# One step of a chunked recurrence dealt anew on all engines, with value products that stream 64 columns

### Which function is being tuned?

```python
q, k, v = blockwise 4x4 products of silu(conv(x_m)), silu(conv(x_m)), x_m
ig, fg = gates from [q, k, v];  lc = cumsum(log_sigmoid(fg))
logD = where(tril, lc[i] - lc[j] + ig[j], -inf);  m = max(logD);  D = exp(logD - m)
Cmat = (q @ k.T) * D
norm = maximum(abs(Cmat.sum(-1)), exp(-m))
h_cell = Cmat / (norm + EPS) @ v
out = ((layernorm(h_cell) * norm_w + skip * x_act) * silu(z)) @ W_down.T
x = x + out                                     # layer 1 on _gn(x)
t = t + causal_softmax_pool(_ln_t(t))           # e = tanh(t fc_w + fc_b) @ score_w
t = t + moe_top2(_ln_t(t))                      # route, 8 experts, gelu
```

### Which lines change?

The two calls `head` and `values`, one of each for every head, are dealt anew: `head` is split in `exponents` and `scores`, and the step now has the scores of heads (0,1), (2,3), (4,5), (6,7) at four places, with the exponents of the pair up to a slot ahead, and the values of a pair next to each other. The order of nearly all other calls changes on TensorE, ScalarE, VectorE, GpSimd and in the ring; functions that did both halves f = 0, 1 take one half. Value products have 64 columns as destination and source: `pO` is laid out with 64 columns a head, of which 33 are read, and the source runs into the next head's values. The one column of the pooling score is streamed as 128 equal columns, and the 8 router columns are repeated 16 times. The rows for the experts are scattered for choice 0 and choice 1 one right after the other.

```diff
         ktok = sb("ktok", [P, B, INNER])
-        vext2 = [sb(f"vext{i}", [P, B, NH, DE]) for i in range(2)]
+        vext2 = [sb(f"vext{i}", [P, B * NH * DE + OS - DE]) for i in range(2)]
...
+                    nc.scalar.activation(osb[:, f, 2 * k:2 * k + 2].rearrange("p b h d -> p (b h) d"),
+                                         pO[k][:, :].rearrange("p (g w) -> p g w", w=OS)[:, :, 0:DE], ACT.Copy).then_inc(sem("half_copied"), 1)
 
             def square(t, f):
                 act.wait_ge(sem("half_copied"), 4 * t + 2 * f + 2)
...
             gate_exps(0)
             gtok_copy(0)
             exps(0, 0)
+            exps(0, 1)
 
             def step(t):
                 now, nxt = t < T, t + 1 < T
                 one, two, three, four = 0 <= t - 1 < T, 0 <= t - 2 < T, 0 <= t - 3 < T, 0 <= t - 4 < T
-                if now:
-                    exps(t, 1)
+                if one:
+                    square(t - 1, 1)
+                if now:
+                    exps(t, 2)
+                if three:
+                    attn_exp(t - 3)
+                if one:
+                    nc.scalar.preload_act_table_set("natural_log_exp_and_others")
                 if two:
                     attn_rows(t - 2)
-                if three:
-                    attn_exp(t - 3)
-                if now:
-                    exps(t, 2)
+                if now:
+                    exps(t, 3)
                 if two:
                     attn_turned(t - 2)
                 if t == 0:
@@ -638,58 +641,60 @@
                     for f in range(HALVES):
                         first_tap(2, f)
                 if now:
-                    exps(t, 3)
-                if nxt:
-                    qkv(t + 1, 0)
+                    exps(t, 4)
                 if four:
                     route_exp(t - 4)
-                if now:
-                    exps(t, 4)
+                if nxt:
+                    qkv(t + 1, 0)
+                if now:
+                    exps(t, 5)
                 if nxt:
                     qkv(t + 1, 1)
+                if now:
+                    out_copy(t, 0)
+                if nxt:
                     qkv(t + 1, 2)
+                if now:
+                    square(t, 0)
+                if nxt:
+                    qkv(t + 1, 3)
                 if four:
                     send_rows(t - 4)
                 if now:
-                    out_copy(t, 0)
-                    square(t, 0)
-                if nxt:
-                    qkv(t + 1, 3)
-                if now:
-                    exps(t, 5)
+                    exps(t, 6)
                 if nxt:
                     gate_inputs(t + 1)
-                    q_copy(t + 1)
-                if now:
-                    exps(t, 6)
+                if now:
+                    exps(t, 7)
+                if nxt:
+                    q_copy(t + 1, 1)
+                    q_copy(t + 1, 0)
                 if three:
                     route_rows(t - 3)
-                if now:
-                    exps(t, 7)
+                if t + 3 < T:
+                    xm_copy(t + 3, 0)
+                    xm_copy(t + 3, 1)
                 if nxt:
                     gate_exps(t + 1)
+                if now:
+                    silu_z(t, 0)
+                    silu_z(t, 1)
+                if two:
+                    attn_tanh(t - 2)
                 if three:
                     rows_turned(t - 3)
+                if t + 2 < T:
+                    silu_x(t + 2)
                 if nxt:
                     exps(t + 1, 0)
+                if now:
+                    out_copy(t, 1)
+                if nxt:
+                    exps(t + 1, 1)
                     gtok_copy(t + 1)
                 if t + 3 < T:
-                    for f in range(HALVES):
-                        xm_copy(t + 3, f)
-                if now:
-                    out_copy(t, 1)
-                    silu_z(t)
-                if t + 2 < T:
-                    silu_x(t + 2)
-                if two:
-                    attn_tanh(t - 2)
-                if now or two:
-                    nc.scalar.preload_act_table_set("natural_log_exp_and_others")
-                if now:
-                    square(t, 1)
-                if t + 3 < T:
-                    for f in range(HALVES):
-                        first_tap(t + 3, f)
+                    first_tap(t + 3, 0)
+                    first_tap(t + 3, 1)
...
@@ -829,7 +837,7 @@
                     last = tr(bank[:, BH * k:BH * k + BH], gm2[:, k, :], ident[0:BH, 0:BH])
                 last.then_inc(written, 1)
 
-            def head(t, h):
+            def exponents(t, h):
 
                 if h == 0:
                     pe.wait_ge(sem("parts_ready"), t + 1)
@@ -841,8 +849,6 @@
                    start=False, stop=False)
                 mm(A[:, :], ident_b[:, :], maskneg[:, :, :].rearrange("p b i -> p (b i)"), start=False,
                    stop=True).then_inc(sem("exponents_ready"), 1)
-                if h % 2 == 0:
-                    scores(t, h)
 
             def scores(t, h):
 
@@ -861,7 +867,8 @@
                     pe.wait_ge(sem("state_ready"), t + 1)
                 after(pe, "half_copied", 4 * t + 2 * f)
                 for b in range(B):
-                    last = mm(pO[b // 2][:, (b % 2) * HPH * DE:(b % 2 + 1) * HPH * DE], qpT[:, f, b, :],
+                    o = pO[b // 2][:, (b % 2) * HPH * OS:(b % 2 + 1) * HPH * OS].rearrange("p (h w) -> p h w", h=HPH)
+                    last = mm(o[:, :, 0:DE], qpT[:, f, b, :],
                               KVm[:, f * B + b, :], start=(b % 2 == 0), stop=False, skip_group_check=True)
                 last.then_inc(sem("state_used"), 1)
 
@@ -869,8 +876,8 @@
 
                 pe.wait_ge(sem("weighted"), NH * t + h + 1)
                 for b in range(B):
-                    o = (b % 2) * HPH * DE + (h % HPH) * DE
-                    last = mm(pO[b // 2][:, o:o + DE], PT[:, h % 2, b, :], vext2[t % 2][:, b, h, :], start=False,
+                    o, w = ((b % 2) * HPH + h % HPH) * OS, (b * NH + h) * DE
+                    last = mm(pO[b // 2][:, o:o + OS], PT[:, h % 2, b, :], vext2[t % 2][:, w:w + OS], start=False,
                               stop=(h % HPH == HPH - 1), skip_group_check=True)
                 if h % HPH == HPH - 1:
                     last.then_inc(sem("half_ready"), 1)
@@ -902,7 +909,8 @@
                 bank, written = claim(pe, s, "score")
                 taken(pe, s, "fc")
                 for b in range(B):
-                    last = mm(bank[:, b:b + 1], qat[:, b, :], scw[:, :], start=True, stop=True)
+                    last = mm(bank[:, P * b:P * b + P], qat[:, b, :], scw[:, 0:1].broadcast_to([C, P]), start=True,
+                              stop=True)
                 last.then_inc(written, 1)
 
             def rows_turn(s):
...
                 last.then_inc(written, 1)
 
             def counts(s):
@@ -942,103 +950,123 @@
                               hn[:, b, HPH * f:HPH * f + HPH, :].rearrange("p h d -> p (h d)"), ident[:, :])
...
             def step(t):
                 now, nxt = t < T, t + 1 < T
                 one, two, three, four = 0 <= t - 1 < T, 0 <= t - 2 < T, 0 <= t - 3 < T, 0 <= t - 4 < T
                 if now:
-                    head(t, 1)
+                    exponents(t, 2)
                 if three:
                     attn_score(t - 3)
                 if now:
                     from_state(t, 0)
                     values(t, 0)
-                    head(t, 2)
+                    exponents(t, 3)
                 if nxt:
                     state(t, 0)
+                if now:
+                    values(t, 1)
+                if nxt:
                     state(t, 1)
                 if now:
-                    values(t, 1)
+                    scores(t, 2)
                 if two:
                     attn_turn(t - 2)
-                if now:
-                    head(t, 3)
                 if nxt:
                     state(t, 2)
+                if now:
+                    exponents(t, 4)
+                if nxt:
                     state(t, 3)
+                if now:
+                    exponents(t, 5)
+                if nxt:
                     qkv(t + 1, 0)
+                if one:
+                    turn_heads(t - 1, 0)
                 if now:
                     values(t, 2)
+                    values(t, 3)
+                if nxt:
+                    qkv(t + 1, 1)
+                    qkv(t + 1, 2)
+                if now:
+                    scores(t, 4)
                 if four:
                     counts(t - 4)
-                if one:
-                    turn_heads(t - 1, 0)
-                if now:
-                    head(t, 4)
-                if nxt:
-                    qkv(t + 1, 1)
-                    qkv(t + 1, 2)
-                if now:
-                    values(t, 3)
+                if nxt:
+                    qkv(t + 1, 3)
```

(231 more changed lines are left out.)

115 lines of the change are left out of this document (49 added, 66 removed), and 8 rows, old and new, of the table STEP.

### What does the profiler show before the change?

The page is one execution under the profiler, slowest core; times in us unless marked ns, Lnnn a source line. Parts: engine busy times, 40 slices in busy tenths (PEclk is TensorE's granted clock), DMA queues, the critical chain, the costliest instruction groups (busy, mean ns, idle before and its releaser), DMA issues.

```text
span 714.7 us, 13292 instructions
## 1 busy us (share of the span) xinstructions
PE 543.3 (76%) x3706; PEld 446.0 (62%) x3739; DVE 453.0 (63%) x1449; ACT 327.9 (46%) x861; POOL 272.4 (38%) x274
## 2 busy tenths in 40 slices
PE   5768987987978977888979889543105999999960
PEld 3456756756747856657748668332105999999960
DVE  7426463754746758948967875755673667766746
ACT  4164534444543554653652653535213555555530
POOL 7201131231231332731741745463561544445440
PEclk9576887977988999988987986765556999999985
DMA  7800000000000000100000100000021222222219
GB/s 160 253 2 1 1 0 1 1 0 1 1 1 0 1 1 1 31 1 0 27 5 1 32 1 27 4 30 16 30 68 45 64 63 68 61 66 63 66 35 342
DMA packets 34576, 28.13 MB, mean 39 GB/s; under 512 B 6823, under 2 KB 30265, under 8 KB 34528
## 3 DMA queue, kind: packets, MB, share of 16 engines
q1 hardware_dynamic: 24288, 16.45, 8.2%
q0 software_dynamic: 4352, 8.47, 3.6%
q10 hardware_dynamic: 5888, 2.62, 1.3%
HBM read 16.36 MB, written 11.67 MB: 39 GB/s over the span
## 4 chain that ended last, share of the span: by engine, by line
PE 47%; DVE 17%; ACT 9%; issue 8%; POOL 6%; DMA 6%; another core or an unknown queue 3%; DVEq 1%; SPq 1%; POOLq 0%; ACTq 0%
PE pO L873 6%; PE pO L1076 5%; PE pS L853 5%; PE pG L783 5%; PE pG L883 3%; POOL expert_rows L1758 3%; PE pS L1063 3%; DVE cacc L1192 3%; PE pA L1063 3%; DVE x_tok L1356 2%; PE pG L813 2%; DVE PT L1251 2%; PE pG L793 2%; PE pO L864 2%
## 5 line engine op out<-in xcount | busy, mean ns | idle before, releaser
L873 PEld LDWEIGHTS pO<-vext,PT 128*128 128x128 f32 x512 | 75.0, 223 | 6.5 <-DVE PT L1251 3.0
L1758 POOL DMA_INDIRECT expert_rows<-xrow,slot x64 | 65.8, 1029 | 33.3 <-issue 16.2
L873 PE MATMUL pO<-vext,PT 128*128 128x33 f32 x512 | 76.1, 298 | 2.5 <-DVE PT L1251 1.8
L1750 POOL TENSOR_TENSOR var<-var,mhalf 128x16 f32<-128x16 f32 x16 | 49.4, 3090 | 61.0 <-DVE var L1283 61.0
L541 ACT ACTIVATE D<-pA 128x512 f32<-128x512 f32 x64 | 37.9, 594 | 69.2 <-remote 35.7
L853 PE MATMUL pS<-qT,xact 32*128 32x128 f32 x512 | 43.2, 315 | 30.3 <-DVE PT L1251 30.1
L1750 POOL TENSOR_TENSOR rs<-rs,mhalf 128x4 f32<-128x4 f32 x16 | 16.4, 1022 | 129.6 <-DVE rs L1369 85.1
L853 PEld LDWEIGHTS pS<-qT,xact 32*128 32x128 f32 x512 | 36.3, 213 | 45.7 <-DVE PT L1251 38.5
L706 ACT ACTIVATE sz<-pA,b1f 128x128 f32<-128x128 f32 x144 | 41.2, 369 | 30.9 <-PE pA L1063 30.9
L706 ACT ACTIVATE sx<-pS,b1f 128x128 f32<-128x128 f32 x144 | 41.2, 369 | 29.2 <-PE pS L1063 29.2
L1251 DVE TENSOR_TENSOR PT<-pS,D 128x512 f32<-128x512 f32 x64 | 43.9, 686 | 15.1 <-PE pS L853 9.8
(11 more groups left out here) (323 smaller groups left out, 1371.9 us busy)
## 6 DMA issues: line engine op xcount, KB each, us to landing
vs<-expert_rows SPq DMA_DIRECT2D x36, 65.0 KB, 1.8
vext<-expert_rows SPq DMA_DIRECT2D x36, 65.0 KB, 1.8
x_tok<-in_x SPq DMA_DIRECT2D x8, 256.0 KB, 6.2
w<-in_L_ffn_W SPq DMA_DIRECT2D x1, 2048.0 KB, 10.3
w<-in_L_ffn_W SPq DMA_DIRECT2D x8, 256.0 KB, 7.0
xT<-expert_out SPq DMA_DIRECT2D x4, 512.0 KB, 5.2
out<-x_tok ACTq DMA_DIRECT2D x8, 256.0 KB, 6.1
expert_rows<-xrow,slot POOLq DMA_INDIRECT x64, 2.4
```

The lines of the kernel that those rows point to most:

```text
L873: last = mm(pO[b // 2][:, o:o + DE], PT[:, h % 2, b, :], vext2[t % 2][:, b, h, :], start=False, stop=(h % HPH == HPH - 1), skip_group_chec ...
L1750: g.tensor_tensor(ap, ap, mhalf[:, 0:n], ALU.pow).then_inc(sem(done), 1)
L1758: g.indirect_dma_start(xs, bass.IndirectOffsetOnAxis(slot[:, k, b:b + 1].bitcast(U32), 0), xrow[:, b, k, :], None).then_inc(sem(f"scattere ...
```

### What were the times without the change?

| | before |
|---|---|
| time, median of 3 | 717.01 us |
| span of the profiled execution | 714.7 us |
| TensorE matmul busy | 543.3 us (76%), 3706 instructions |
| weight loads (overlap the matmuls) | 446.0 us (62%) |
| VectorE busy | 453.0 us (63%) |
| ScalarE busy | 327.9 us (46%) |
| GpSimd busy | 272.4 us (38%) |

### What did the forecast say?

TensorE, with its gaps and lowered clock, was taken to bound the recurrence steps. Gaps and clock less new waits were netted at about 3.3 us in seven full steps, 23 us, plus 1 us in short stretches: 693 us, range 672 to 715.

### Did it help?

New time over old: 0.9039, so faster.

| | before | after |
|---|---|---|
| time, median | 716.94 us (4 runs) | 649.01 us (4 runs, 647.97 to 650.08) |
| ratio, 95% interval | | 0.9039 (0.9007 to 0.9071) |
| span of the profiled execution | 714.7 us | 646.2 us |
| seven steps, first to last read of the state | 357.2 us | 295.7 us |
| from there to the experts' stage | 127.4 us | 119.5 us |

The steps gave 61.5 of the 68.5 us of span, and the stretch behind them 7.9, of which 6.9 lie in the first half of the last full step, from its first read of the state to its second (19.0 and 12.1 us).

The account below looks back on a forecast made before the run.

Parts of the forecast that it names:

- TensorE with its waits bounds the steps: Eight recurrence steps: TensorE bounds them, busy 44.6 to 46.8 of about 52 us, with 5 to 8 us of gaps.
- wide columns cost nothing by themselves: Value, score and logit products: wider columns cost nearly nothing; 33-column value product 296 ns, weight load 221 ns.
- the clock: TensorE in the steps: denser work may lift granted clock from 0.87 to 0.90, taking 1.5 us off 45 us busy.
- The term of the gaps: TensorE per step: 2 to 2.5 us of the score product's wait and 1 us of other gaps go.
- the score product's wait for the weighting: TensorE's largest wait, 3.5 us a step, at score pairs issued after an exponent group; 2 to 2.5 us should go.
- other gaps: TensorE's gaps in a step besides the score product's wait: 1 us should go.
- new waits: Per step, 1 us added: masked state follows eight scatters in steps 4 to 7, exponentials follow Silu and its table load.
- The feared side: VectorE and GpSimd release masked state or weighting late; steps lose 3.5 us, take 4.5 us: 724 us; slower 0.16.
- The draining steps and the experts' stage: After the full steps: four draining steps and the expert stage, 230 us together, keep their time.

### Why was the prediction right in direction and 44 us too high?

The prediction was 693 us, 672 to 715, and faster; the kernel took 649.0 us.

**The main cause.** In the seven full steps, 61.5 us shorter, TensorE had the same work at full clock (263 and 264 us). The gaps between its matmuls fell from 51.5 to 23.7 us, and its granted clock rose from 0.86 to 0.97, which took its busy time from 305.7 to 272.0 us. By runs: with all columns narrow again the new order alone took 671.4 us, so 46 of the 68 us are the order's and 22 the columns', once the order is there; put into the old order the columns gave 9 us. In the order two places count most. With only the weighting of head 1 put back behind softmax and head norms the kernel took 673.6 to 686.3 us, with only the z and pooling products and their Silu put back to the end of the step 690.1 us.

**Right: TensorE with its waits bounds the steps, and wide columns cost nothing by themselves.** The median value product took 275 ns with 64 columns and 277 ns with 33, in the old order as in the new.

**The step that failed most: the clock.** The prediction let it rise from 0.87 to 0.90, 1.5 us a step. It rose to 0.97 over the seven steps, and busy time fell by 33.7 us in them, 4.8 a step. The columns were counted as harmless, with clock as an afterthought; taking them back costs 22 us with no more gaps (22.0 us). Where the fifth step meets the sixth the clock fell from the level of 2.4 GHz to that of 1.2 GHz in both kernels, a few us behind the same gap of 1.0 us. With wide columns it was back after 3 us, with narrow ones after 14, though TensorE was busy in all of them, and the sixth step took 44.3 and 53.3 us. Over the seven steps the lower level took 20 us with wide columns and 69 with narrow. The Trainium skill ("TensorE: Matmul & The Clock Gate", Part 1) says that the default state of the array is throttled and that activity releases the throttle. The traces agree that the clock has two levels and follows what TensorE does, but being busy alone did not release it for 14 us of narrow products. The section "HAM oscillation" of that page of the Trainium skill blames idle gaps for a fall. The falls in these two traces do come a few us behind gaps of 0.5 to 2 us, but a gap does not decide by itself: the kernel with the z products put late had six gaps of 0.9 to 1.8 us, 8.2 us in all, in a step of 47.8 us and kept its clock at 1.00.

**The term of the gaps was too small as well.** The prediction took 2 to 2.5 us a step off the score product's wait for the weighting, 1 us off other gaps, and added 1 us of new waits. (With the 1.5 us of clock that sums to 3.5 to 4.0 us a step, not to its 3.3; the slip is at most 5 us in seven steps.) Gaps fell by 27.8 us, 4 a step, up to 4 us of it a matter of missing records. It looked at TensorE's own list, where scores come late in the pair. That part by itself, put into the kernel before, closes 1 us a step and gives 694.8 us, mostly through the clock, about what was forecast for the whole; that it is near is luck. What it missed is the chain behind the wait. Before, the z product (the output gate of the cell), its Silu with a table load, the pooling product, the router logits, the pooling score, its softmax and the head norms of an older chunk stood in series ahead of the weighting of head 1, 11.8 us at the boundary of a step. After, z and pooling products come before the last values of the step, and the weighting comes before softmax and norms. Putting only the z group back costs 41 us, putting only the weighting back 25 to 37. So each link is needed, and neither price can be added to the other.

**The parts do not add.** The weighting moved up by itself in the kernel before gave 719.8 us against 716.2, because VectorE then waited 71.4 us for D, the exponentials that it multiplies into the scores, which ScalarE made behind the Silu group. Head 1 ready early on three engines gave 726.5 us against 717.2. Scores late, head 1 early, wide columns and the z group early together gave 678.4 us, 39 of the 68 us. With exponents of heads 4 to 7 a slot later the changed kernel took 658.4 us, so having them ahead is worth 9 us in it. What the rest of the other 29 us consists of is open, and so is why head 1 early made the old order slower (711.7 us with scores late, 694.8 without head 1 early): the rows show a lower clock there, 0.84 against 0.89, but not its cause.

**The feared side did not come.** The prediction set 1 us a step for the masked state (the carried state by heads, made on GpSimd) behind eight scatters and for exponentials behind the Silu group. With the masked state between the scatters again the kernel took 654.7 us, 6 more, so its old place is no better. D of head 1 made still later, at the start of its step, gave 649.4 us, so it has slack there; no run put it ahead of the Silu group. The draining steps and the experts' stage kept their time within 1 us but for the first half of the last full step, 19.0 to 12.1 us, at a clock of 0.62 and 0.95.

### What carries over to other kernels?

When TensorE waits for another engine at a step's boundary, follow the chain of waits back through that engine's whole list before sizing the term; in an in-order list one call for an older piece of work can hold the next head. Split the span of a stretch into busy time times granted clock, gaps, and the rest: if the product is the same in two kernels, all of the difference is gaps and clock. Where the clock swings and weight loads set the pace, give narrow products more columns: in four orders of the same work it was worth 1, 9, 19 and 22 us, and it never cost.

### What did the runs show of the hardware?

Busy time times granted clock over seven steps stayed within 260 and 266 us in all twenty kernels, while busy time ran from 271 to 313 us. Behind the same gap of 1.0 us at the start of the sixth step the clock stayed down for 3 us with all products wide, for 14 with all narrow and for 10 with only score and logits narrow, with TensorE busy; with only the values narrow it did not fall there. What widening is worth did not follow the gaps (1 and 19 us in two orders that have 47.0 and 47.2 us of them in seven steps with wide columns); what decides it is open. Widening the eight smallest products of a step, of 1 and of 8 columns, was worth 8 us; widening its 32 value products was worth 3 us in two executions and 14 in two others. How closely executions of one kernel agree did not follow the mean clock of the steps: 647.97 to 650.08 us at 0.97, but 656.9 to 663.1 at 0.97 in another order, and 677.7 to 678.9 at 0.94; the narrow version took 665.6 to 674.3 us, and 13 executions of the kernel before 709.6 to 725.8.
